# Moving the square and sum behind two RMS norms from GpSimd and VectorE to ACT

## The chip, the core and the metric

The kernel runs on one core of a Trainium2 chip. The core has five engines that work side by side, each through its own queue in order: TensorE (PE in the profile) for matrix products, VectorE (DVE), ScalarE (ACT), GpSimd (POOL) and SyncE (SP), which here issues the DMAs. They meet only at semaphores. The metric is device time in microseconds of one execution; a kernel's figure is the median of its runs.

## The reference, cut to what matters

The input is 16 batches of 512 tokens with 128 features. Each token row is layer-normalised, and the result goes through two blocks whose outputs are added to the input:

```
xn  = layernorm(x)
x   = x + attention(xn) + ffn(xn)

ffn(src):
  sa     = rope_attention(src)                     # 16 heads of 8
  x1     = rmsnorm(src + sa, norm1_w)
  shared = swiglu(x1 @ W_shared_in) @ W_shared_out
  routed = sum over 8 experts of (swiglu(x1 @ W1_shared) @ W2[e]) * gate[:, e]
  return rmsnorm(x1 + shared + routed, norm2_w)

rmsnorm(x, w) = x * rsqrt(mean(x * x, axis=-1) + 1e-6) * w
```

The change is in `mean(x * x)` of the two `rmsnorm` calls. Everything is float32.

## The kernel before, in words

A batch is four tiles of 128 tokens; a tile has its tokens on the 128 partitions. The kernel is a software pipeline over batches, written out by hand. For each `b` from -1 to 18 every engine runs `even(b)` and then `odd(b)`. A step has 64 quarters: 16 heads by four tiles of queries. In each quarter TensorE makes one `score` matmul of one attention and one `shift` matmul of the other, VectorE takes the row maximum of the scores (line 864), and ACT takes the exponential of the shifted scores (line 718, `weigh`). Every fourth quarter TensorE also multiplies weights by values (line 603, `value`). Score and shift results go through three PSUM banks each: `score` of quarter t waits until VectorE has reduced quarter t - 3, `shift` of quarter t until ACT has done the exponential of quarter t - 3.

All other products share one further PSUM bank, `side_ps`. The tables `EVEN` and `ODD` (lines 63 to 68) say at which quarter TensorE does which of these side jobs, behind that quarter's score and shift. A side job waits until the bank has been freed by whoever read the job before (`side_free`). The table `AT` (line 76) and the function `after` say at which quarter ACT and VectorE do their part. In an even step the jobs in question are: `x1T` at quarter 3 (copied out by ACT at 3), `max_rope1` at quarter 5 (a transpose of row maxima, copied out by ACT at 5 as `max_rows`, line 727), `v1` at quarter 8 (line 655, copied by ACT). In an odd step: `y_rope` at quarter 40, which VectorE adds into `x1` at quarter 43 (line 880), `exp7` at 46 (line 682), mixed by VectorE at 46 and 47 (lines 904 and 909), and `max_rope0` at 50.

The two RMS norms run late behind their batch. `out_sb` of batch b - 3 is finished in an even step: GpSimd adds its two halves (`join`, line 1157), squares them into the tile `square` (line 1195), which lies in the memory of `tanh`; VectorE sums each tile's rows at quarter 5 (`mean_square`, line 928, `AT["square_out"]`); GpSimd makes the reciprocal root (`root`), ACT scales the rows at quarter 16 (`scale`, line 748), GpSimd multiplies by the norm's weights. `x1` of batch b - 1 goes the same way in an odd step: square on GpSimd (line 1207) after the addition at quarter 43, sum on VectorE at quarter 45 (`AT["square_x1"]`), scaling on ACT at quarter 53. The root and what follows wait on the semaphore `summed`. Since `square` lies in `tanh`, ACT's first tanh of a step waits on `summed` too.

The out norm is live in 16 steps, 14 of them with a full set of exponentials beside it and 13 (b = 3 to 15) with a `v1` behind it; the x1 norm runs in 16 odd steps, 15 of them (b = 1 to 15) beside attention work.

Of the kernel before, what the change touches and what calls it, by code (L numbers as in the profile page):

```python
# [86 lines left out]
def live(b, lag):  # L87

    return not isinstance(b, int) or 0 <= b + lag < B
# [33 lines left out]
def cnt(b, lag, per, k):  # L123

    return b * per + (lag * per + k)


def need(eng, semaphore, value):

    if not isinstance(value, int) or value > 0:  # L130
        eng.wait_ge(semaphore, value)
# [32 lines left out]
def layer_kernel(nc, x, wq, wkcT, wk, wvcT, wvp, wvr, wo, w_up, w_out, w2, w_gate, bias, norms, consts, out):  # L164
    ctx = ExitStack()
    with ctx:
# [3 lines left out]
        def sem(name):  # L170
            return ctx.enter_context(nc.semaphore(name))
# [75 lines left out]
        rms = sb("rms", [128, 2, NT])  # L247
        x1T = sb("x1T", [128, S])
        tanh = sb("tanh", [128, S])
        square = tanh[:, :].rearrange("p (t c) -> p t c", t=NT)  # L250
        others = sb("others", [128, NT, 128])
        hidden = sb("hidden", [128, 4, S])
        logits = sb("logits", [128, NT, NL])
# [60 lines left out]
        inv_done = sem("inv_done")  # L314
        res_landed = sem("res_landed")
        res_moved = sem("res_moved")
        squared = sem("squared")
        summed = sem("summed")
        mean_done = sem("mean_done")
        rms_done = sem("rms_done")  # L320
# [388 lines left out]
        def _(act):  # L709
# [28 lines left out]
            def copy_side(b, job, dst):  # L738
                if live(b, LAG[job]):
                    full(act, b, job)  # L740
                    act.activation(dst, bank(b, job), ACT.Copy).then_inc(free(b, job), 1)

            def scale(b, dst, which, lag):

                if live(b, lag) and b + lag < B - 1:
                    act.wait_ge(rms_done, norms_done(b, lag, which) + 1)
                    for tile in range(NT):
                        scaling = act.activation(dst[:, tile, :], dst[:, tile, :], ACT.Copy,
                                                 scale=rms[:, which, tile:tile + 1])
                    scaling.then_inc(rms_used[which], 1)  # L750
# [20 lines left out]
            def even(b):  # L771
                for t in range(UNIT):
                    weigh(b, -1, ROPE, t)
                    if t == AT["scale_out"]:
                        scale(b, out_sb, 1, -3)
                    if t == after("even", "x1T", AT["act_x1T"]):
                        copy_side(b, "x1T", x1T[:, :])
                    if t == after("even", "max_rope1", AT["act_max_rope1"]):
                        copy_max(b, "max_rope1")
                    part(b, 0, t, "q_rope", AT["hi0"], ROPE, roped[:, 0, :], q_parts, True)  # L780
                    part(b, 0, t, "k_rope", AT["hi1"], ROPE, roped[:, 1, :], k_parts, True)
                    for n in range(4):
                        if t == after("even", f"up{n}", AT["act_up"]) and live(b, -2):
                            full(act, b, f"up{n}")
                            if n:
                                taken(act, b, f"up{n - 1}")
                            else:
                                need(act, summed, norms_done(b, -1, 0))
                            act.activation(tanh[:, :], bank(b, f"up{n}"), ACT.Tanh, scale=0.5).then_inc(tanh_done, 1)  # L789
                    if t == AT["copy1"]:  # L790
                        copy_o(b, "o_plain1")
                    part(b, 0, t, "q_rope", AT["mid0"], ROPE, q_rest[:, :], q_parts, False)
                    part(b, 0, t, "k_rope", AT["mid1"], ROPE, k_rest[:, :], k_parts, False)
                    if t == after("even", "max_plain0", AT["act_max_plain0"]):
                        copy_max(b, "max_plain0")
                    if t == AT["z"] and live(b, -2):
                        act.wait_ge(route, cnt(b, -2, ROUTE_A + ROUTE_B, ROUTE_A))
                        act.activation(ez[:], z[:], ACT.Exp).then_inc(z_exp, 1)
                    if t == AT["copy0"]:
                        copy_o(b, "o_rope0")  # L800
                    for n in range(2):
                        if t == after("even", f"v{n}", AT["act_v"]) and live(b, 0):
                            for a in range(2):
                                need(act, v_placed[a], cnt(b, 0, 2, 2))
                            copy_side(b, f"v{n}", v_stage[:, 2 * n:2 * n + 2, :, :].rearrange("p t a c -> p (t a c)"))

            def odd(b):
                for t in range(UNIT):
                    weigh(b, 0, PLAIN, t)
                    if t == AT["scale_x1"]:  # L810
                        scale(b, x1, 0, -1)
                    if t == after("odd", "max_plain1", AT["act_max_plain1"]):
                        copy_max(b, "max_plain1")
                    if t == after("odd", "xnT", AT["act_xnT"]):
                        copy_side(b, "xnT", xnT[:, :])
                    part(b, 1, t, "q_plain", after("odd", "q_plain", AT["act_q_plain"]), PLAIN, bank(b, "q_plain"), q_parts, True)
                    part(b, 1, t, "q_plain", after("odd", "q_plain", AT["act_q_plain_2"]), PLAIN, q_rest[:, :], q_parts, False)
                    part(b, 1, t, "k_plain", after("odd", "k_plain", AT["act_k_plain"]), PLAIN, bank(b, "k_plain"), k_parts, True)
                    part(b, 1, t, "k_plain", after("odd", "k_plain", AT["act_k_plain_2"]), PLAIN, k_rest[:, :], k_parts, False)
                    if t == AT["copy1"]:  # L820
                        copy_o(b, "o_rope1")
                    if t == after("odd", "max_rope0", AT["act_max_rope0"]):
                        copy_max(b, "max_rope0")
                    if t == AT["copy0"]:
                        copy_o(b, "o_plain0")
                    if t == UNIT - 1 and b == -1:
                        for gh in range(2):
                            for term in range(TERMS):
                                if gh == 0 and term in (0, 2, 5):
                                    act.wait_ge((hi_done, mid_done, lo_done)[K_PART[term]][PLAIN], 2)  # L830
                                for ab in range(2):
                                    place_term(act, PLAIN, gh, term, ab, False)
# [10 lines left out]
        def _(dve):  # L843
# [79 lines left out]
                    dve.wait_ge(res_moved, 16 * B)  # L923
                    dve.tensor_tensor(dst[:], dst[:], res_old[:], ALU.add).then_inc(final_done, 1)

            def mean_square(b, which, lag):
                dve.wait_ge(squared, norms_done(b, lag, which) + 1)
                dve.tensor_reduce(sums[:, which, :], square, AX.X, ALU.add).then_inc(summed, 1)

            def even(b):  # L930
                for t in range(UNIT):
                    maximum(b, PLAIN, t)
                    if t == AT["square_out"] and live(b, -3):
                        mean_square(b, 1, -3)
                    if t == AT["scale_out"] and b - 3 == B - 1:
                        last_norm(out_sb, 1, scaled, B)
                    if t == after("even", "gates", AT["dve_gates"]) and live(b, -2):
# [46 lines left out]
            def odd(b):  # L984
                for t in range(UNIT):
# [18 lines left out]
                    if t == after("odd", "y_rope", AT["dve_y_rope"]) and live(b, -1):  # L1004
                        dve.wait_ge(old_landed, cnt(b, -1, 16, 16))
                        taken(dve, b, "shared_out")
                        add_side(b, "y_rope", x1[:], xn_old[:])
                    if t == AT["square_x1"] and live(b, -1):
                        mean_square(b, 0, -1)
                    if t == AT["scale_x1"] and b - 1 == B - 1:  # L1010
                        last_norm(x1, 0, x1_done, B)
                    for n, job in enumerate(("q_rope", "k_rope")):
# [11 lines left out]
        def _(pool):  # L1024
# [167 lines left out]
            def square_out(b):  # L1192
                if live(b, -3):
                    join(b)
                    pool.tensor_tensor(square, out_sb[:], out_sb[:], ALU.mult).then_inc(squared, 1)

            def finish(b):
                if live(b, -3) and b - 3 < B - 1:
# [1 line left out]
                    pool.wait_ge(scaled, cnt(b, -3, 1, 1))  # L1200
                    pool.wait_ge(res_moved, cnt(b, -3, 16, 16))
                    pool.tensor_tensor(out_sb[:], out_sb[:], res_old[:], ALU.add).then_inc(final_done, 1)

            def square_x1(b):
                if live(b, -1):
                    taken(pool, b, "y_rope")
                    pool.tensor_tensor(square, x1[:], x1[:], ALU.mult).then_inc(squared, 1)

            def spread_of_x(b):
                if live(b, 1):  # L1210
# [31 lines left out]
            def odd(b):  # L1242
                clip(b, 0)
                split_max(b, "max_plain1")
                clip(b, 1)
                clip(b, 2)
                clip(b, 3)
                clip(b, 4)
                third(b, 1, PLAIN, 0, q_rest, q_parts)
                clip(b, 5)  # L1250
                third(b, 1, PLAIN, 1, k_rest, k_parts)
                clip(b, 6)
                divide(b, ROPE)
                clip(b, 7)
                clip(b, 8)
                clip(b, 9)
                split_max(b, "max_rope0")
                square_x1(b)
                clip(b, 10)
                place_v(b, ROPE)  # L1260
                root(b, -1, 0)
                clip(b, 11)
                clip(b, 12)
                norm_weight(b, x1, 0, -1, x1_done)
                clip(b, 13)
                clip(b, 14)
# [56 lines left out]
```

## Time and profile before

| | us |
|---|---|
| median of 3 runs | 1905.19 (1902.2 to 1907.93) |
| profiled execution | 1911.27 |
| its span, first to last instruction | 1909.3 |
| PE busy | 1789.6 (94%) |
| DVE busy | 1646.5 (86%) |
| ACT busy | 1312.8 (69%) |
| POOL busy | 1075.1 (56%) |

The busy times are of the whole span and of one profiled execution. The page cuts the span into 40 slices; TensorE is at nine tenths or more in nearly all of them, VectorE at eight or nine tenths. A part of the page follows the chain of work that ended last, from the last instruction back to whatever released it. Timelines list an engine's instructions in order; neighbours of one line are merged, and the number in brackets is the idle time in front with the instruction that ended it. Instructions on one engine overlap by a little, so a start can lie ahead of the end before it. `PEld` is TensorE's weight load.

### The profile page before, as it was taken

To read this page: it belongs to the slowest core of one execution; us is meant where nothing else is said; L and a number is where in the kernel's file an instruction comes from. 1 tells how busy PE (TensorE), PEld (TensorE's weight loads), DVE (VectorE), ACT (ScalarE), POOL (GpSimd) and SP (SyncE) were. 2 spreads that over 40 slices of the span, in tenths; PEclk is the share of its full clock that TensorE was granted. 3 is DMA by queue.
4 is the path that set the end of the run, shared out by engine and by line. 5 is a ranking of instruction groups with operands and counts; after the bars stand their busy time and mean duration, and the time that the engine had idled before them with its cause. 6 is when DMAs were issued, how large, how long until landed. Compare 5 with 4: busy or idle time off the path is not lost.

```text
span 1909.3 us, 33382 instructions
## 1 busy us (share of the span) xinstructions
PE 1789.6 (94%) x10244; PEld 528.7 (28%) x10244; DVE 1646.5 (86%) x3134; ACT 1312.8 (69%) x2575; POOL 1075.1 (56%) x1452
## 2 busy tenths in 40 slices
PE   5998899999999999999999999999999999999986
PEld 1222222322222232222223222222322222232233
DVE  4998799989899999999999899899989998998534
ACT  1387676768677676877767687676768777676730
POOL 3464746556474655657465565746556574663613
PEclk9999899999999999999999999999999999999997
DMA  4122221212222121222213122221312222121110
GB/s 125 34 66 71 64 78 57 84 57 73 69 58 83 53 88 57 73 72 59 83 53 89 56 73 71 59 83 52 89 57 73 72 59 81 53 80 53 36 35 17
DMA packets 120250, 126.30 MB, mean 66 GB/s; under 512 B 35196, under 2 KB 86780, under 8 KB 119932
## 3 DMA queue, kind: packets, MB, share of 16 engines
q1 hardware_dynamic: 119112, 123.39, 21.7%
q8 instruction: 81, 1.33, 0.3%
q10 hardware_dynamic: 960, 0.79, 0.2%
q14 instruction: 97, 0.79, 0.1%
HBM read 29.11 MB, written 22.02 MB: 27 GB/s over the span
## 4 chain that ended last, share of the span: by engine, by line
PE 54%; DVE 26%; SPq 9%; issue 5%; DMA 4%; ACT 2%; POOL 1%; POOLq 0%; DVEq 0%; ACTq 0%
DVE negmax L864 17%; PE score_ps L569 16%; PE o_ps L603 14%; PE side_ps L682 10%; SPq L413 7%; PE side_ps L669 3%; PE side_ps L651 2%; PE side_ps L655 2%; PE side_ps L639 1%; PE shift_ps L584 1%; DVE hidden L946 1%; DVE roped L1017 1%; DMA res_old<-res_new 1%; DVE hidden L952 1%; PE side_ps L674 1%
## 5 line engine op out<-in xcount | busy, mean ns | idle before, releaser
L718 ACT ACTIVATE weights<-shift_ps 128x512 f32<-128x512 f32 x2048 | 1107.6, 601 | 417.4 <-PE shift_ps L584 378.4
L864 DVE TENSOR_REDUCE negmax<-score_ps 128x1 f32<-128x512 f32 x2048 | 1293.8, 681 | 102.3 <-PE score_ps L569 97.3
L569 PE MATMUL score_ps<-kt,qt 48*128 48x512 bf16 x2048 | 662.0, 393 | 50.7 <-DVE negmax L864 39.6
L584 PE MATMUL shift_ps<-qt,kt 51*128 51x512 bf16 x2048 | 652.2, 387 | 10.0 <-ACT weights L718 5.3
L1096 POOL TENSOR_SCALAR weights<-weights 128x2048 f32<-128x2048 f32 x256 | 484.5, 1893 | 286.2 <-ACT weights L718 271.5
L603 PE MATMUL o_ps<-weights,vt 128*32 128x512 f32 x4096 | 551.3, 611 | 2.3 <-POOL weights L1096 2.0
L569 PEld LDWEIGHTS score_ps<-kt,qt 48*128 48x128 bf16 x2048 | 145.0, 94 | 812.8 <-DVE negmax L864 695.1
L682 PE MATMUL side_ps<-w_sb,hidden 128*128 128x512 f32 x448 | 222.2, 619 | 2.9 <-DVE x L880 2.9
L584 PEld LDWEIGHTS shift_ps<-qt,kt 51*128 51x128 bf16 x2048 | 148.0, 94 | 57.8 <-ACT weights L718 45.4
L669 PE MATMUL side_ps<-x1T,w_up_sb 128*128 128x512 f32 x242 | 136.1, 644 | 6.8 <-DVE hidden L952 3.0
L603 PEld LDWEIGHTS o_ps<-weights,vt 128*32 128x32 f32 x4096 | 81.3, 108 | 174.3 <-issue 162.0
L904 DVE SCALAR_TENSOR_TENSOR out_sb<-side_ps,gate,out_sb 128x128 f32<-128x128 f32 x224 | 77.6, 346 | 46.0 <-PE side_ps L682 45.1
L682 PEld LDWEIGHTS side_ps<-w_sb,hidden 128*128 128x128 f32 x448 | 76.0, 189 | 102.0 <-issue 53.5
L1175 POOL TENSOR_TENSOR headsT<-heads_raw,inv_wide 128x512 f32<-128x512 f32 x32 | 40.8, 1276 | 112.5 <-DMA inv_wide<-inv_rows 106.7
L1130 POOL TENSOR_TENSOR z<-sel,top 128x16 f32<-128x16 f32 x16 | 3.4, 215 | 142.0 <-DVE top L962 142.0
L651 PE MATMUL side_ps<-xnT,wq_sb 128*128 128x512 f32 x96 | 58.2, 691 | 2.8 <-DVE q_rest L996 1.4
L909 DVE SCALAR_TENSOR_TENSOR others<-side_ps,gate,others 128x128 f32<-128x128 f32 x168 | 57.6, 343 | 0.0
L727 ACT ACTIVATE max_rows<-side_ps 24x512 bf16<-24x512 bf16 x64 | 37.1, 579 | 27.1 <-PE side_ps L632 27.1
L736 ACT ACTIVATE o_sb<-o_ps 128x512 f32<-128x512 f32 x64 | 38.5, 601 | 19.8 <-PE o_ps L603 18.5
L1220 POOL TENSOR_SCALAR xn_new<-x_in,moments,ln_rstd 128x128 f32<-128x128 f32 x64 | 50.2, 796 | 1.7
L669 PEld LDWEIGHTS side_ps<-x1T,w_up_sb 128*128 128x128 f32 x242 | 36.1, 188 | 50.6 <-DVE hidden L946 24.0
L946 DVE SCALAR_TENSOR_TENSOR hidden<-tanh,side_ps 128x512 f32<-128x512 f32 x60 | 40.7, 678 | 9.6 <-ACT tanh L789 9.6
(141 smaller groups left out, 1396.5 us busy)
## 6 DMA issues: line engine op xcount, KB each, us to landing
qt<-q_parts SPq DMA_DIRECT2D x768, 32.0 KB
kt<-k_parts SPq DMA_DIRECT2D x744, 32.0 KB
o_rows<-o_sb SPq DMA_DIRECT2D x64, 256.0 KB, 2.0
swung<-turned SPq DMA_DIRECT2D x64, 128.0 KB, 3.0
heads_raw<-o_rows SPq DMA_DIRECT2D x64, 128.0 KB
inv_wide<-inv_rows SPq DMA_DIRECT2D x32, 256.0 KB, 3.3
x_in<-in_x_dram SPq DMA_DIRECT2D x16, 256.0 KB, 3.5
xn_mid<-xn_new SPq DMA_DIRECT2D x16, 256.0 KB, 3.3
```

Source lines behind the costliest of these rows:

```text
L413: eng.dma_start(to[a][row:row + 8, 4 * gh:4 * gh + 4, :], parts[a][c:128:4, part[t], :]).then_inc(qk_landed[a][gh], 16)
L569: pe.matmul(score_ps[:, score_bank(a, t), :], qt[a][row:row + HROWS, slot, 128 * tile:128 * tile + 128], kt[a][row:row + HROWS, slot, :], ...
L584: pe.matmul(shift_ps[:, shift_bank(a, t), :], kt[a][row:row + HROWS + MROWS, slot, 128 * tile:128 * tile + 128], qt[a][row:row + HROWS + M ...
L603: mm = pe.matmul(o_ps[32 * j:32 * j + 32, :], vt[a][:, tile, 4 * (quad // 2) + j, 16 * ab:16 * ab + 32], weights[:, 4 * (quad % 2) + j, ti ...
L651: pe.matmul(to, w, xnT[:, :], start=True, stop=True).then_inc(side_full[at], 1)
L669: pe.matmul(to, w_up_sb[:, w, :], x1T[:, :], start=True, stop=True).then_inc(side_full[at], 1)
L682: mm = pe.matmul(to, hidden[:, 2 + c, 128 * tile:128 * tile + 128], w2_sb[:, c, 512 * e:512 * e + 512], start=(c == 0), stop=(c == 1))
L718: act.activation(weights[:, i % 8, tile, :], shift_ps[:, shift_bank(a, t), :], ACT.Exp, scale=SCALE).then_inc(weighed, 1)
L864: dve.tensor_reduce(negmax[:, i // 8, tile, i % 8:i % 8 + 1], score_ps[:, score_bank(a, t), :], AX.X, ALU.max, negate=True).then_inc(max_t ...
L904: dve.scalar_tensor_tensor(out=out_sb[:, tile, :], in0=product(0), scalar=share_of(0), in1=out_sb[:, tile, :], op0=ALU.mult, op1=ALU.add)
L946: dve.scalar_tensor_tensor(out=hidden[:, n, :], in0=tanh[:, :], scalar=1.0, in1=bank(b, f"up{n}"), op0=ALU.add, op1=ALU.mult).then_inc(fre ...
L1096: pool.tensor_scalar(weights[:, i % 8], weights[:, i % 8], CEILING, FLOOR, ALU.min, ALU.max).then_inc(clip_pool, 1)
```

## The change

ACT squares a tile and gives its row sums in the same ACTIVATE (function Square, with `accum_out` into `sums`), four tiles per norm. GpSimd's squares and VectorE's sums go, and with them the semaphore `squared`. The squares themselves go to a tile of their own, so the tanh no longer waits on `summed`. ACT now waits itself: for `joined` (GpSimd's addition) in the even step and for VectorE's addition into `x1` in the odd one. The quarters stay 5 and 45; in the even step ACT does the squares behind the exponential of quarter 5 and ahead of its `max_rows` copy.

```diff
-        square = tanh[:, :].rearrange("p (t c) -> p t c", t=NT)
+        squares = sb("squares", [128, NT, 128])
...
+            def sum_squares(b, src, which, lag):
+
+                if live(b, lag):
+                    need(act, summed, norms_done(b, lag, which))
+                    if which == 0:
+                        taken(act, b, "y_rope")
+                    else:
+                        act.wait_ge(joined, cnt(b, lag, 1, 1))
+                    for tile in range(NT):
+                        summing = act.activation(squares[:, tile, :], src[:, tile, :], ACT.Square,
+                                                 accum_out=sums[:, which, tile:tile + 1])
+                    summing.then_inc(summed, 1)
...
             def even(b):
                 for t in range(UNIT):
                     weigh(b, -1, ROPE, t)
+                    if t == AT["square_out"]:
+                        sum_squares(b, out_sb, 1, -3)
...
-                            else:
-                                need(act, summed, norms_done(b, -1, 0))
                             act.activation(tanh[:, :], bank(b, f"up{n}"), ACT.Tanh, scale=0.5).then_inc(tanh_done, 1)
...
             def odd(b):
                 for t in range(UNIT):
                     weigh(b, 0, PLAIN, t)
+                    if t == AT["square_x1"]:
+                        sum_squares(b, x1, 0, -1)
...
-            def mean_square(b, which, lag):
-                dve.wait_ge(squared, norms_done(b, lag, which) + 1)
-                dve.tensor_reduce(sums[:, which, :], square, AX.X, ALU.add).then_inc(summed, 1)
...
-                    if t == AT["square_out"] and live(b, -3):
-                        mean_square(b, 1, -3)
...
-                    if t == AT["square_x1"] and live(b, -1):
-                        mean_square(b, 0, -1)
...
             def square_out(b):
                 if live(b, -3):
                     join(b)
-                    pool.tensor_tensor(square, out_sb[:], out_sb[:], ALU.mult).then_inc(squared, 1)
...
-            def square_x1(b):
-                if live(b, -1):
-                    taken(pool, b, "y_rope")
-                    pool.tensor_tensor(square, x1[:], x1[:], ALU.mult).then_inc(squared, 1)
...
-                square_x1(b)
```

## Rows read from the trace of the kernel before

**Rows 1.** The page: busy times, and the chain that ended last by engine.
```profile
PE 1789.6 (94%) x10244; PEld 528.7 (28%) x10244; DVE 1646.5 (86%) x3134; ACT 1312.8 (69%) x2575; POOL 1075.1 (56%) x1452
...
PE 54%; DVE 26%; SPq 9%; issue 5%; DMA 4%; ACT 2%; POOL 1%; POOLq 0%; DVEq 0%; ACTq 0%
```
**Rows 2.** Busy us by stretch: PE, PEld, DVE, ACT, POOL; granted clock, DMA.
```profile
1008.00:1031.00 23.00, 22.62 (x142) 7.07 (x140) 20.51 (x35) 20.35 (x43) 11.46 (x21) 1.00 0.26 81
980.00:1004.00 24.00, 22.58 (x138) 6.13 (x134) 22.82 (x45) 16.96 (x34) 21.10 (x19) 1.00 0.21 60
```
**Rows 3.** Groups by line and form: busy us, mean ns, idle before.
```profile
L718 ACT ACTIVATE weights<-shift_ps 128x512 f32<-128x512 f32 x2048 | 1107.6, 601 | 417.4 <-PE shift_ps L584 378.4 <-PE o_ps L603 35.8
...
L928 DVE TENSOR_REDUCE sums<-tanh 128x4 f32<-128x512 f32 x32 | 21.8, 682 | 9.0 <-POOL tanh L1195 7.9 <-POOL tanh L1207 1.1
...
L748 ACT ACTIVATE out_sb<-out_sb,rms 128x128 f32<-128x128 f32 x60 | 19.0, 390 | 0.0
...
L1195 POOL TENSOR_TENSOR tanh<-out_sb 128x512 f32<-128x512 f32 x16 | 16.6, 1039 | 1.3
...
L798 ACT ACTIVATE ez<-z 128x20 f32<-128x20 f32 x16 | 3.5, 219 | 25.8 <-POOL z L1130 25.8
...
L837 ACT ACT_TABLE_LOAD x1 | 1.3, 1283 | 0.7 <-PEq L1311 0.7
```
**Rows 4.** ACT's timeline, even step 9: start, length, work [idle before].
```profile
1009.85 0.60 ACT L741 ACTIVATE x1T<-side_ps 128x512 f32<-128x512 f32 x1
1010.34 1.08 ACT L718 ACTIVATE weights<-shift_ps 128x512 f32<-128x512 f32 x2
1011.29 0.58 ACT L727 ACTIVATE max_rows<-side_ps 24x512 bf16<-24x512 bf16 x1
```
**Rows 5.** TensorE's timeline, the same stretch.
```profile
1010.50 0.39 PE L632 MATMUL side_ps<-ident_bf,max_parts 128*24 128x128 bf16 x4
...
1012.67 1.13 PE L655 MATMUL side_ps<-wv_sb,xnT 128*128 128x256 f32 x4
```
**Rows 6.** The same copy and projection in even steps 3 and 15.
```profile
341.82 0.58 ACT L727 ACTIVATE max_rows<-side_ps 24x512 bf16<-24x512 bf16 x1
...
343.20 1.13 PE L655 MATMUL side_ps<-wv_sb,xnT 128*128 128x256 f32 x4
...
1682.22 0.58 ACT L727 ACTIVATE max_rows<-side_ps 24x512 bf16<-24x512 bf16 x1
...
1683.61 1.13 PE L655 MATMUL side_ps<-wv_sb,xnT 128*128 128x256 f32 x4
```
**Rows 7.** GpSimd's and VectorE's timelines, even step 9.
```profile
1008.86 1.27 POOL L1157 TENSOR_TENSOR out_sb<-out_sb,others 128x512 f32<-128x512 f32 x1
...
1011.37 0.68 DVE L928 TENSOR_REDUCE sums<-tanh 128x4 f32<-128x512 f32 x1
...
1014.16 1.89 DVE L864 TENSOR_REDUCE negmax<-score_ps 128x1 f32<-128x512 f32 x3 [0.32 <-PE score_ps L569]
...
1024.90 1.29 DVE L864 TENSOR_REDUCE negmax<-score_ps 128x1 f32<-128x512 f32 x2 [0.34 <-PE score_ps L569]
```
**Rows 8.** Timelines of TensorE, VectorE and ACT, odd step 8.
```profile
989.63 1.98 PE L682 MATMUL side_ps<-w_sb,hidden 128*128 128x512 f32 x4 [0.20 <-DVE x L880]
...
994.30 0.39 PE L569 MATMUL score_ps<-kt,qt 48*128 48x512 bf16 x1 [0.21 <-DVE negmax L864]
...
990.73 0.69 DVE L928 TENSOR_REDUCE sums<-tanh 128x4 f32<-128x512 f32 x1
991.33 0.68 DVE L864 TENSOR_REDUCE negmax<-score_ps 128x1 f32<-128x512 f32 x1
991.93 0.34 DVE L904 SCALAR_TENSOR_TENSOR out_sb<-side_ps,gate,out_sb 128x128 f32<-128x128 f32 x1
...
988.87 1.57 ACT L718 ACTIVATE weights<-shift_ps 128x512 f32<-128x512 f32 x3 [0.17 <-PE shift_ps L584]
992.00 0.60 ACT L718 ACTIVATE weights<-shift_ps 128x512 f32<-128x512 f32 x1 [1.56 <-PE shift_ps L584]
```

More of the change, by code:

```diff
@@ L316, in layer_kernel @@
         res_moved = sem("res_moved")
-        squared = sem("squared")
         summed = sem("summed")
```

## The prediction

> **What bounds the kernel now.** I read the page's busy times and its chain of waits first, then busy times by stretch, then the groups by line and form for durations, then each engine's timeline around the two places that the change touches. TensorE is busy for 94% of the span and VectorE for 86%; the chain that ended last lies 54% on TensorE, 26% on VectorE and 2% on ACT [rows 1]. So ACT, at 69%, is no bound on average. The average hides where the new work lands. One batch takes some 112 us. In the 23 us after an even step begins, ACT is busy 20.35 us and TensorE 22.62; in the 24 us around the end of an odd step it is VectorE that is full, 22.82 us, and ACT has 7 us free [rows 2]. The two stretches have to be costed separately: the square of `out_sb` sits in the first, that of `x1` in the second.
>
> **What is removed.** Per batch, two squares on GpSimd of 1.04 us each and two sums on VectorE, 32 in all at 682 ns [rows 3]. In a run of VectorE work one such instruction takes a place of 0.60 us: the sum starts at 990.73 and the next reduction at 991.33 [rows 8].
>
> **What is added.** Eight ACTIVATEs per batch, in two bursts of four, each 128x128 out of SBUF with an accumulator output. The trace has no ACTIVATE that accumulates, so I bound a burst, A, from both sides. The two forms without a pointer operand are 601 ns for 512 elements and 219 ns for 20 [rows 3]; the line through them gives 0.30 us for 128. Neighbours on ACT overlap by about 0.1 us: the second ACTIVATE of the pair at 1010.34 ends at 1011.42, and the copy behind it starts at 1011.29 [rows 4]. If the accumulator costs nothing, A = 4 x (0.30 - 0.10) = 0.8 us. If reading it out is a small instruction of its own after each tile, priced like the smallest ACTIVATE of the trace (0.22), and overlaps on one side only, A = 4 x (0.30 + 0.22 - 0.10) = 1.7 us. If each tile costs as much as the in-place scaling of a 128x128 tile (0.39 [rows 3]) plus that 0.22, without overlap, A = 2.4 us. I take 1.7: a sum over 128 elements has to be finished before it can be written to `sums`, so I expect a separate readout.
>
> The Trainium skill (ScalarE: Activation LUTs, section What ACT_TABLE_LOAD costs) prices an ACTIVATE with immediates at 186 ns + 0.833 ns per element, with 93 ns of overlap back to back; by it 512 elements are 612 ns, where the trace has 601. It names an accumulator output and gives it no price; by that rule alone a burst would be 0.8 us, which is the first rival below. Its section Rules for kernel authors advises VectorE rather than ScalarE for multiplications, which speaks against the change in the stretch where ACT is full.
>
> **The even burst, on the path.** ACT works through one queue in order. At quarter 5 of an even step it now does: the exponentials of quarters 4 and 5, then the four squares, then the copy `max_rows`<-`side_ps`. That copy frees the only side bank, and TensorE, in order too, wants the bank at quarter 8 for the v projection (line 655). Before, the copy ends at 1011.87 and the projection starts at 1012.67, 0.80 us later [rows 4, 5]. In the first and the last of the steps 3 to 15, 13 in number, the same distance is 0.80 and 0.81 us [rows 6]. TensorE needs about 0.05 us after such a release: the copy of `x1T` ends at 1010.45 and the next transposes start at 1010.50 [rows 4, 5]. So 0.75 us of the burst is hidden and the rest stalls TensorE: 1.7 - 0.75 = 0.95 us. The new wait on `joined` adds nothing: GpSimd's sum ends at 1010.13 [rows 7], and ACT gets there at 1011.3.
>
> Queued behind the burst on ACT are the copy, the exponentials of quarters 6 to 8 and the q and v copies. TensorE's shift matmul of quarter t needs the exponential of quarter t - 3. After the stall these move together with TensorE (three exponentials at 0.48 us each against three score and shift pairs behind a projection of 1.13 us), so I charge the stall once. Does it come back later in the step? VectorE could only return it if VectorE were late, and it is early: after the removed sum it still waits 0.32 us for a score, and at 1024.90 again 0.34 us [rows 7]. For the same reason the 0.60 us that VectorE saves at 1011.37 brings nothing. 13 x 0.95 = 12.4 us lost.
>
> **The odd burst, hidden, and a gain.** At quarter 45 ACT has the three exponentials that start at 988.87 (quarters 44 to 46), then idles 1.56 us before 992.00 [rows 8]. The burst goes in behind the second, at about 989.84, and ends at 991.54; quarter 46 then ends near 992.1, and quarter 47 starts 0.02 us late. The wait for `x1` is over by then, since TensorE's product at 989.63 was itself released by it. Without that idle stretch the burst would delay the shift matmuls by its length less the two quarters of slack; up to A = 1.7 it costs nothing, above that a further idle spell behind it still takes up part.
>
> Here the removed sum lies on VectorE's full stretch. The reduction of quarter 46 moves up by 0.60 us, but the mix behind it, at 991.93, needs the product that starts at 989.63 and lasts 1.98 us, so until 991.61 [rows 8]. It can move up by about 0.3 us, and with it the score matmul of 994.30, which waited 0.21 us for VectorE. 15 odd steps x 0.3 = 4.5 us gained.
>
> **The rest.** GpSimd loses 2 x 1.04 us per batch; it is busy 1075 of 1909 us and not on the path, so that is worth nothing in the middle. In the last steps a square and a sum in a row (1.04 + 0.68 = 1.72 us) become a burst of 1.7: nothing, give or take 2 us.
>
> **Sum.** 12.4 - 4.5 = +7.9 us on the profiled execution's 1911.27 us (span 1909.3), which is 6.1 us above the median of the three runs. On the median: 1905.19 + 7.9 = 1913.
>
> **Rivals.**
> *The accumulator is nearly free.* A = 0.8 us: 13 x 0.05 - 4.5 = -3.9 us, 1901. For it: the ACTIVATE reads each element once anyway. Against: four results have to reach `sums`. Up to A = 1.5 us (13 x 0.75 - 4.5 = +5.3) the time stays within the noise.
> *VectorE sets the pace (the faster side).* The chain has 26% on VectorE. If the path through the odd stretch lets the whole 0.60 us go, 15 x 0.60 = 9 us, and if the even copy has room that I don't see, 1896; if the even sums count as well, 13 x 0.60 more, 1888. It decides as soon as A is under 0.75 us and the product at 989.63 moves up with VectorE. Against: the idle spells of VectorE in the even stretch.
> *A dear accumulator.* A = 2.4: 13 x 1.65 = 21.5 us, less the 4.5: +17, 1922.
> *Square needs another activation table.* One table load, of 1.28 us, is in the whole trace, though Exp, Tanh and Copy alternate [rows 3]; if Square had a table of its own each burst would hold two loads, A = 1.7 + 2.6 = 4.3: 13 x 3.55 + 15 x about 1.8 - 4.5 = +69, 1974. Nothing in the trace speaks for it.
>
> **Chances.** What three runs of this kernel can tell from no change is about 0.3%, 5.7 us. Forecast with A from 1.5 to 2.5 us (including the dear accumulator): 0.62, in nearly all of it slower. Cheap accumulator, within 0.3%: 0.23. VectorE's pace, faster: 0.11. Table: 0.04. That makes faster 0.11, within 0.26 (with the lower edge of the forecast), slower 0.63. The range 1902 to 1925 takes in A from 0.8 to 2.5 us and leaves out the pace rival and the table.
>
> **What would show it.** Right: a wait of the v projection (line 655) or its weight load on ACT's `max_rows` copy, some 13 times about 1 us; four ACTIVATEs and their readouts taking 1.5 to 2 us before that copy; in the odd stretch VectorE's mix starting where the product ends, and no wait of shift matmuls there. Wrong: a burst under 1.2 us, or an unchanged 0.8 us between copy and projection; TensorE's stall won back before the end of the even step; a second table load.

## The result, and the profile after

The changed kernel takes 1911.41 us (median of 17 runs, 1907.98 to 1919.14), the kernel before 1907.29 beside it (median of 17 runs as well). The ratio is taken from the fast runs alone, which leaves out one run of 8847.79 us of the kernel before. It is 1.0033, with a 95% interval of 1.0022 to 1.0044: slower by about 6 us, where the two medians differ by 4.1. Forecast were 7.9 us on the three runs known then, 1913. The direction came out, and the size roughly; the terms of the sum did not, as the profile shows.

The first thing to look up is the unknown of the forecast, the length of a burst. The groups by line and form of the changed kernel (busy us, mean ns, idle before) have the new work in two rows per norm:

```profile
L751 ACT ACTIVATE squares<-out_sb 128x128 f32<-128x128 f32 x64 | 19.0, 313 | 22.6 <-POOL out_sb L1163 22.6
...
L751 ACT ACTIVATION_READ_ACCUMULATOR squares<-out_sb 128x1 f32 x64 | 13.1, 205 | 0.0
...
L851 ACT ACT_TABLE_LOAD x1 | 1.3, 1283 | 0.7 <-PEq L1310 0.7
```

So the one ACTIVATE of the change runs as two instructions: the readout of the accumulator is an instruction of its own, 205 ns. And there is still one table load in the whole execution, which ends the table rival. ACT's timeline in even step 9, where [rows 4] had the copy right behind the exponentials:

```profile
1009.54 0.60 ACT L717 ACTIVATE weights<-shift_ps 128x512 f32<-128x512 f32 x1
1010.02 0.32 ACT L751 ACTIVATE squares<-out_sb 128x128 f32<-128x128 f32 x1
1010.22 0.21 ACT L751 ACTIVATION_READ_ACCUMULATOR squares<-out_sb 128x1 f32 x1
1010.31 0.32 ACT L751 ACTIVATE squares<-out_sb 128x128 f32<-128x128 f32 x1
...
1011.18 0.57 ACT L726 ACTIVATE max_rows<-side_ps 24x512 bf16<-24x512 bf16 x1
```

A tile takes 0.29 us from start to start and the burst 1010.02 to 1011.18, 1.16 us: both the square and its readout overlap with the instruction behind them. TensorE's timeline at the same place, beside [rows 5], and its waits (total us, times, longest):

```profile
1011.81 1.13 PE L654 MATMUL side_ps<-wv_sb,xnT 128*128 128x256 f32 x4 [0.34 <-ACT max_rows L726]
1012.87 0.39 PE L568 MATMUL score_ps<-kt,qt 48*128 48x512 bf16 x1
```
```profile
PE shift_ps L583 <- ACT weights L717: 7.1, 26, 1.3
PE side_ps L654 <- ACT max_rows L726: 4.4, 13, 0.3
```

The v projection now waits for the copy, 0.06 us behind its end at 1011.75 where there were 0.80 us, and it does so exactly 13 times. The burst's 1.16 us less 0.75 makes 0.41 us per step, of which 0.34 shows as idle time: the projection starts 0.73 us behind the score matmul ahead of it (1011.08 to 1011.81), and 0.32 us behind it where no burst is in the way (1009.03 to 1009.35 in e7, below). The same hand-over in steps 3 and 15, against [rows 6], is the copy at 340.85 and at 1680.30:

```profile
340.85 0.57 ACT L726 ACTIVATE max_rows<-side_ps 24x512 bf16<-24x512 bf16 x1
...
1680.30 0.57 ACT L726 ACTIVATE max_rows<-side_ps 24x512 bf16<-24x512 bf16 x1
```

Now the odd step, against [rows 8], on VectorE and TensorE:

```profile
988.47 1.88 DVE L878 TENSOR_REDUCE negmax<-score_ps 128x1 f32<-128x512 f32 x3
990.63 0.35 DVE L918 SCALAR_TENSOR_TENSOR out_sb<-side_ps,gate,out_sb 128x128 f32<-128x128 f32 x1 [0.28 <-PE side_ps L681]
```
```profile
988.61 1.98 PE L681 MATMUL side_ps<-w_sb,hidden 128*128 128x512 f32 x4 [0.21 <-DVE x L894]
...
992.60 0.39 PE L631 MATMUL side_ps<-ident_bf,max_parts 128*24 128x128 bf16 x4
993.02 0.39 PE L568 MATMUL score_ps<-kt,qt 48*128 48x512 bf16 x1
```

With the sum gone, VectorE itself waits 0.28 us for the product: the mix starts 0.04 us behind its end at 990.59. From the start of the product to the score matmul of quarter 51 it is 4.41 us (988.61 to 993.02), where it was 4.67 (989.63 to 994.30): 0.26 us gained. On ACT the burst lies at 988.83 to 989.99 in idle time, as foreseen.

These two terms give 13 x 0.41 - 15 x 0.26 = 5.3 - 3.9 = +1.4 us. The other 5 us lie in a place that the forecast had at nothing. At the copy of step 15 the changed kernel is still 1.9 us ahead of the one before (1680.30 against 1682.22 in [rows 6]), and at the transposes of quarter 5 of step 16 it is 1.4 ahead:

```profile
1790.82 0.39 PE L632 MATMUL side_ps<-ident_bf,max_parts 128*24 128x128 bf16 x4 [0.15 <-ACT x1T L741]
```
```profile
1789.41 0.39 PE L631 MATMUL side_ps<-ident_bf,max_parts 128*24 128x128 bf16 x4 [0.15 <-ACT x1T L740]
```

The first line is of the kernel before, the second of the changed one. At the end the changed kernel is 7.6 us behind (span 1916.9 against 1909.3), so it loses 9.0 us from there on. That is this pair of executions; both lie above the medians of their kernels (1919.02 and 1911.27 us). (The steps from 3 to 15 even come out 0.95 us shorter in this pair of executions, where the two terms make them 1.8 longer; the runs of one kernel spread over more than that, so I read the terms from the waits at their places and not from such differences.) The timelines of TensorE and ACT in step 16, the last even step with exponentials, and below them the same shift matmul in the kernel before:

```profile
1790.27 1.06 PE L602 MATMUL o_ps<-weights,vt 128*32 128x512 f32 x8
1791.27 0.39 PE L583 MATMUL shift_ps<-qt,kt 51*128 51x512 bf16 x1
1792.93 1.34 PE L583 MATMUL shift_ps<-qt,kt 51*128 51x512 bf16 x3 [1.28 <-ACT weights L717]
1794.20 1.82 PE L602 MATMUL o_ps<-weights,vt 128*32 128x512 f32 x8
...
1790.65 0.31 ACT L751 ACTIVATE squares<-out_sb 128x128 f32<-128x128 f32 x1 [0.31 <-POOL out_sb L1163]
```
```profile
1793.74 0.39 PE L584 MATMUL shift_ps<-qt,kt 51*128 51x512 bf16 x1 [0.15 <-ACT weights L718]
```

and busy times by stretch (PE, PEld, DVE, ACT, POOL, then granted clock, DMA share, GB/s):

```profile
1790.00:1800.00 10.00, 8.54 (x34) 3.10 (x32) 0.20 (x1) 6.03 (x18) 2.57 (x8) 0.72 0.09 31
1800.00:1810.00 10.00, 10.00 (x27) 1.53 (x26) 1.37 (x2) 4.86 (x12) 0.65 (x3) 0.50 0.00 1
1810.00:1820.00 10.00, 10.00 (x33) 2.17 (x32) 2.11 (x5) 6.30 (x14) 1.95 (x3) 0.76 0.15 44
```

In this step there are no scores and no v projection between the shift matmuls, so TensorE comes to the shift of quarter 9 sooner and stands still for 1.28 us behind the burst, where it was 0.15 us before. The burst itself waits 0.31 us for GpSimd's sum. From about 1794 on the granted clock is 0.50 for some 20 us, that is 1.2 in place of 2.4 GHz. Eight value matmuls took 1.06 us before the drop and take 1.82 in it. In the kernel before, the first 20 of these 30 us read, at full clock:

```profile
1790.00:1800.00 10.00, 9.70 (x56) 3.09 (x54) 1.57 (x3) 8.17 (x17) 5.58 (x14) 1.00 0.08 30
1800.00:1810.00 10.00, 10.00 (x42) 2.50 (x42) 2.80 (x6) 8.57 (x20) 1.48 (x2) 1.00 0.12 41
```

The theory to be tested has three parts: a stall of 0.41 us in 13 even steps, a gain of 0.26 us in 15 odd steps, and a wait in step 16 with a drop in the clock behind it. The rival is that the steady steps make all of the difference and the drop is chance.

### The profile page after: what moved, and what is told of

Read it like the earlier page. It is cut to its first block, busy times and chain, and to the rows that moved or that the text cites. A ratio compares the mean times of both kernels' runs of the same rounds, so it can differ in the third digit from the quotient of the medians.

```text
span 1916.9 us, 33589 instructions
## 1 busy us (share of the span) xinstructions
PE 1795.4 (94%) x10244; PEld 531.7 (28%) x10244; DVE 1628.6 (85%) x3102; ACT 1343.9 (70%) x2831; POOL 1042.4 (54%) x1420
## 4 chain that ended last, share of the span: by engine, by line
PE 57%; DVE 24%; SPq 8%; issue 4%; ACT 4%; DMA 3%; POOL 1%; POOLq 0%; ACTq 0%; DVEq 0%
PE score_ps L568 16%; DVE negmax L878 16%; PE o_ps L602 15%; PE side_ps L681 11%; SPq L412 7%; PE side_ps L668 4%; PE side_ps L650 2%; PE side_ps L654 2%; PE side_ps L638 2%; ACT weights L717 1%; PE shift_ps L583 1%; DVE hidden L954 1%; DVE roped L1023 1%; PE side_ps L673 1%; DVE hidden L960 1%
## 5 line engine op out<-in xcount | busy, mean ns | idle before, releaser
L960 DVE SCALAR_TENSOR_TENSOR hidden<-hidden,side_ps 128x512 f32<-128x512 f32 x61 | 41.4, 679 | 12.3 <-PE side_ps L668 12.1
```

Source lines behind the costliest of these rows:

```text
L960: dve.scalar_tensor_tensor(out=hidden[:, n, :], in0=hidden[:, n, :], scalar=0.5, in1=bank(b, f"down{n}"), op0=ALU.mult, op1=ALU.mult).then ...
```

## Experiments

Each is timed beside the kernel before on the same chip; ratios are to that. The first four share a chip and their runs of the kernel before, and so do the last four.

| kernel | median us | ratio, 95% interval |
|---|---|---|
| changed kernel, again (e1) | 1911.28 | 1.0042, 1.0024 to 1.0060 |
| step 16's burst later (e2) | 1908.30 | 1.0016, 1.0004 to 1.0027 |
| even norm alone on ACT (e3) | 1917.93 | 1.0076, 1.0060 to 1.0093 |
| odd norm alone on ACT (e4) | 1903.01 | 0.9991, 0.9980 to 1.0003 |
| even burst behind the copy (e5) | 1915.07 | 1.0051, 1.0028 to 1.0074 |
| even burst twice (e6) | 1931.94 | 1.0141, 1.0125 to 1.0157 |
| even burst at quarter 16 (e7) | 1900.84 | 0.9974, 0.9962 to 0.9987 |
| changed kernel, third time (e8) | 1914.24 | 1.0044, 1.0031 to 1.0057 |

**The changed kernel again (e1, and e8 beside the last three).**

> The changed kernel once more, for the spread of its profiles. Theory T (three parts: +0.41 us in each of 13 even steps = +5.3, -0.26 us in each of 15 odd steps = -3.9, and a wait of TensorE of about 1.3 us in step 16, after which the granted clock drops to half for some 20 us in some executions, at about +8 us): 1.002 to 1.005 of the kernel before, single runs in two clusters some 8 us apart; in the profile even stalls of 0.41 us as in the first profile, and half clock near 1795 us present or absent. Rival R (all of the difference is in the steady steps, the drop in clock is chance): 1.003, one cluster.

> The changed kernel on this chip, as the base for the other three, and a third profile of it: 1.002 to 1.005 of the kernel before; half clock near 1795 us or not.

1.0042 and 1.0044. The even stall is the same 13 times 0.34 us of idle in both profiles. The granted clock dips near 1795 us in all three profiles of this kernel, but by different amounts: over the stretch 1790 to 1830 us it is 0.74, 0.66 and 0.91 of full speed, against 1.00 before. The row of e1, whose profiled execution is the longest of this kernel with 1926.33 us, and that of e8:

```profile
1790.00:1830.00 40.00, 38.06 (x130) 9.18 (x126) 4.82 (x10) 23.24 (x54) 9.76 (x20) 0.66 0.10 33
```
```profile
1790.00:1830.00 40.00, 38.07 (x174) 10.94 (x173) 6.89 (x16) 30.08 (x66) 14.07 (x39) 0.91 0.14 46
```

In e1 single runs reach from 1907.87 to 1926.33; they are spread out, and the two clusters that I expected are not there. The loss in the last steps is of varying size. From the transposes of quarter 5 of step 16 to the last instruction the three profiles take 127.5, 130.6 and 121.6 us, the kernel before 118.5. The wait is the same in all three (1.28, 1.29 and 1.28 us); with two levels of the clock, the means of 0.74, 0.66 and 0.91 over 40 us are some 21, 27 and 7 us at the lower one. The losses of 9.0, 12.1 and 3.1 us go with that length, not with the wait itself.

**Step 16 alone (e2).**

```diff
-                    if t == AT["square_out"]:
+                    if t == (11 if b == B else AT["square_out"]):
                         sum_squares(b, out_sb, 1, -3)
```

> As the changed kernel, but in the last full even step (16), and there alone, ACT does its squares at quarter 11 in place of quarter 5. T: TensorE no longer waits 1.3 us in that step and the clock stays whole; the steady steps keep +5.3 - 3.9 = +1.4 us, so 1.000 to 1.0015 of the kernel before and no runs 8 us above the others. R: the same ratio as the changed kernel, 1.003.

1.0016, just above the range: the move of one burst out of sixteen brings back 0.26% (1.0042 to 1.0016), about 5 us by the ratios and 3 by the medians; the intervals of e1 and e2 still touch. What is left, 0.16% or 3 us, holds the +1.4 us of the steady terms (0.07%) inside its interval. TensorE's wait in step 16 shrinks from 1.28 to 0.16 us, the clock stays whole, and the tail from those transposes on is back at 117.9 us:

```profile
1793.65 0.39 PE L583 MATMUL shift_ps<-qt,kt 51*128 51x512 bf16 x1 [0.16 <-ACT weights L717]
```
```profile
1790.00:1830.00 40.00, 39.37 (x205) 12.05 (x208) 8.10 (x17) 32.89 (x73) 12.63 (x36) 1.00 0.14 46
```

The rival falls: its 1.003 lies above the interval, and the steady steps make the smaller part of the difference.

**Each half alone (e3 and e4).** In e3 the odd norm goes back to GpSimd and VectorE, in e4 the even one, each with a tile of its own for the square. These are the lines of e3; in e4 it is the call at `square_out` that goes:

```diff
+            def mean_square(b, which, lag):
+                dve.wait_ge(squared, cnt(b, lag, 1, 1))
+                dve.tensor_reduce(sums[:, which, :], square[:], AX.X, ALU.add).then_inc(summed, 1)
...
-                    if t == AT["square_x1"]:
-                        sum_squares(b, x1, 0, -1)
```

> Only the even norm (out_sb) on ACT; the square and sum of x1 stay on GpSimd and VectorE (with a tile of their own for the square). T: +5.3 us from the 13 stalls plus the tail, 1.004 to 1.007 of the kernel before; in the profile 0.41 us of stall before the v projection and VectorE's sum back in the odd step, with no gain at quarter 51. R (the even stall is won back): 1.000 to 1.003.

> Only the odd norm (x1) on ACT; the square and sum of out_sb stay on GpSimd and VectorE (square in a tile of its own). T: 15 x 0.26 = 3.9 us faster, 0.998 of the kernel before, no stall at the v projection, no half clock near 1795 us. Rival (the burst in the odd step costs what the sum gave): 1.000.

e3: 1.0076, or 14 us, a little above the range. Its profile has the 13 stalls of 0.34 us and again a lower clock in the last steps (0.87 over 1790 to 1830 us). 5.3 us are the stalls. The tail does not make the other 9: in the profiled execution (1918.28 us, near the median) the wait in step 16 is 1.01 us, and from the transposes on it takes 120.3 us, 1.9 more than before. Where the rest lies is not shown. e4: 0.9991, about 2 us faster. It has no wait at the v projection and a clock of 1.00 over 1790 to 1830 us. The interval holds both the 0.998 of the theory and the 1.000 of its rival, so the time alone doesn't decide; the odd gain rests on the timelines above, on e7 and on the length of a step, at the end of this section. Together the two halves make 1.0067, where the whole change is 1.0042 in e1; the intervals leave room for that.

**Behind the copy (e5).** In the same quarter, with the squares taken from their place ahead of the copy and put behind it:

```diff
                         copy_max(b, "max_rope1")
+                        sum_squares(b, out_sb, 1, -3)
```

> As the changed kernel, but in the even step ACT does the squares behind the copy of the row maxima, in the same quarter 5. If the side bank alone is what the burst delays, the v projection starts on time and the even stall is gone: 5.3 us less than the changed kernel. My theory: the exponentials of quarters 6 to 8 are then 1.16 us late, and the shift matmul of quarter 11 had 0.77 us to spare for the last of them, so TensorE waits 0.4 us there instead, on the exponentials: the same time as the changed kernel within 2 us.

1.0051 with an interval of 0.46%: no better than the changed kernel, as my theory had it. TensorE's timeline shows the wait in its new place:

```profile
1015.03 1.13 PE L654 MATMUL side_ps<-wv_sb,xnT 128*128 128x256 f32 x4
...
1016.53 0.38 PE L568 MATMUL score_ps<-kt,qt 48*128 48x512 bf16 x1
1016.87 0.39 PE L583 MATMUL shift_ps<-qt,kt 51*128 51x512 bf16 x1
```

The v projection starts 0.81 us behind the copy again. But the shift matmul of quarter 11 starts 0.34 us behind its score, where the two used to start together: it waits for the exponential of quarter 8, which now stands behind the burst. It is not one copy that is late; ACT's queue has some 0.75 us to spare at this place, whichever instruction is taken last. In step 16 the wait is 0.82 us, and the clock falls here too (0.79 over 1790 to 1830 us).

**Twice (e6).**

```diff
                         act.wait_ge(joined, cnt(b, lag, 1, 1))
+                        for tile in range(NT):
+                            act.activation(squares2[:, tile, :], src[:, tile, :], ACT.Square,
+                                           accum_out=sums2[:, tile:tile + 1])
```

> As the changed kernel, with the even burst done twice (the first time into tiles that nothing reads). The burst grows from 1.16 to 2.33 us; if 0.75 us of it is hidden and the rest stalls TensorE, each of 13 steps stalls 1.57 us in place of 0.41: +15 us on the changed kernel, plus what step 16 adds, 1.010 to 1.013 of the kernel before. Rival (part of the stall is won back in VectorE's stretch): under +8 us on the changed kernel.

1.0141, a little above the range. Against e8, with the same runs of the kernel before, that is 0.97%, 18 us; 13 x 1.17 are 15, and step 16 has a longer wait as well (2.17 us). TensorE's waits give the rule at a second length of the burst:

```profile
PE side_ps L656 <- ACT max_rows L728: 19.6, 13, 1.5
...
1020.70 1.13 PE L656 MATMUL side_ps<-wv_sb,xnT 128*128 128x256 f32 x4 [1.51 <-ACT max_rows L728]
```

13 times 1.51 us of idle in place of 0.34: the added 1.17 us goes through to TensorE one for one and none comes back within the step. None of these 13 waits is followed by a fall of the clock: it is 1.00 in the 20 us around each of them, as in the row below around the wait at 1020.70. Behind the wait of step 16 it does fall (0.91 over 1790 to 1830 us).

```profile
1016.00:1036.00 20.00, 18.33 (x115) 6.00 (x113) 15.70 (x27) 19.69 (x54) 8.32 (x15) 1.00 0.19 61
```

**Where ACT has room (e7).** The even burst takes the scaling's place at quarter 16, the scaling goes to quarter 25, and GpSimd makes the root in a gap in which it waited for VectorE's router maximum:

```diff
-..."square_out": 5, "scale_out": 16,
+..."square_out": 16, "scale_out": 25,
...
                     then(tt(sel0[:], sel0[:], sel1[:], ALU.add))
+                    root(b, -3, 1)
...
-                root(b, -3, 1)
+                if live(b, -3) and not live(b, -2):
+                    root(b, -3, 1)
```

> As the changed kernel, but the even burst goes to quarter 16, where ACT did the scaling of out_sb; the scaling goes to quarter 25, and GpSimd makes the root between the two halves of its wait for the router's maximum. ACT's queue up to quarter 16 is then as long as before the change. My theory: no stall at the v projection, none in step 16, the odd gain stays: 15 x 0.26 = 3.9 us faster than the kernel before, 0.998, about 7 to 8 us faster than the changed kernel. Rival (ACT is too full anywhere in the even step): 1.001 to 1.003.

0.9974: 5 us faster than the kernel before; the interval ends below 1, and that of the changed kernel (e8) begins above it. The v projection is on time (1009.35, 0.80 us behind the copy), the clock stays whole (1.00 over 1790 to 1830 us), and ACT does the squares in a place that already held a burst of the same length:

```profile
1016.79 0.60 ACT L717 ACTIVATE weights<-shift_ps 128x512 f32<-128x512 f32 x1 [0.37 <-PE shift_ps L583]
1017.29 0.30 ACT L751 ACTIVATE squares<-out_sb 128x128 f32<-128x128 f32 x1
...
1024.63 1.27 ACT L760 ACTIVATE out_sb<-out_sb,rms 128x128 f32<-128x128 f32 x4
```

**The terms in the length of a step.** At the start of an even step a score matmul waits about 0.83 us for VectorE in every kernel; from one such place to the next is one batch, an even and an odd step. Here are the two of steps 3 and 4, before and in e4:

```profile
334.38 0.39 PE L569 MATMUL score_ps<-kt,qt 48*128 48x512 bf16 x1 [0.83 <-DVE negmax L864]
...
445.18 0.39 PE L569 MATMUL score_ps<-kt,qt 48*128 48x512 bf16 x1 [0.82 <-DVE negmax L864]
```
```profile
333.45 0.39 PE L570 MATMUL score_ps<-kt,qt 48*128 48x512 bf16 x1 [0.83 <-DVE negmax L878]
...
444.01 0.39 PE L570 MATMUL score_ps<-kt,qt 48*128 48x512 bf16 x1 [0.82 <-DVE negmax L878]
```

Single batches are up to 6 us longer than others of the same kernel, so the table takes the shortest of the twelve between steps 3 and 15:

| kernel | shortest batch, us | against before | by the terms |
|---|---|---|---|
| before | 110.80 | | |
| changed, three profiles | 110.96, 110.97, 110.93 | +0.13 to +0.17 | 0.41 - 0.26 = +0.15 |
| even norm alone (e3) | 111.23 | +0.43 | +0.41 |
| odd norm alone (e4) | 110.56 | -0.24 | -0.26 |
| behind the copy (e5) | 110.88 | +0.08 | 0.34 - 0.26 = +0.08 |
| burst twice (e6) | 112.11 | +1.31 | 1.57 - 0.26 = +1.31 |
| at quarter 16 (e7) | 110.53 | -0.27 | -0.26 |

So both steady terms show, each by itself, where the times of e3 and e4 leave them open. An undisturbed batch of e3 is longer by its stall alone, so its other loss lies elsewhere.

## Why the prediction was right, and where not

**The place and the wait: right.** The side bank, the copy behind the burst, 0.75 us hidden, 13 steps, one stall per step that doesn't come back: the waits show the 13, e6 shows that the burst's length goes through one for one, e5 that the same slack bounds ACT's queue by another instruction, and the shortest batches that the stall stays.

**The length of a burst: too large.** The step was "overlaps on one side only, A = 4 x (0.30 + 0.22 - 0.10) = 1.7 us". The square has 0.31 and the readout 0.205 us, near the 0.30 and 0.22 of the line and the smallest ACTIVATE; but both overlap, by about 0.11 us each, and A is 1.16. So the stall is 0.41 instead of 0.95 us, and the term 5.3 instead of 12.4 us. The separate readout, for which I had argued, is there. The rival of a free accumulator, at 0.8 us, lies 0.36 us below the measured burst, and my 1.7 lies 0.54 above it. By my own list a burst under 1.2 us was a sign of being wrong, and up to 1.5 us I had put the time within the noise. The Trainium skill (ScalarE: Activation LUTs, section What ACT_TABLE_LOAD costs) prices an ACTIVATE with immediates at 186 ns + 0.833 ns per element, which makes an estimate of 293 ns for the 128 elements of a square alone; the trace has 306 to 313.

**The odd step: right.** 0.26 us per step for "about 0.3 us", held by the product of TensorE as foreseen, and the burst fully in ACT's idle time. GpSimd's relief was worth nothing that shows.

**The last steps: wrong.** The step "nothing, give or take 2 us" counted only the square and sum in a row. I had treated step 16 as the end of the pipeline, though it has its 64 exponentials, and TensorE has no scores and no v projection there to fill the time until the next of them. The wait of 1.28 us and the low clock behind it cost about 5 us by e2. That the wait on GpSimd's sum adds nothing held in the steady steps and not here, where it is 0.31 us.

So the total was right by luck: an overpriced stall stood in for an omitted tail. 5.3 - 3.9 + 5 = 6.4 us stand against 12.4 - 4.5 + 0 = 7.9, and 0.33% or 6.3 us were measured. What stays open: why e3 loses some 9 us beyond its stalls, of which its tail shows about 2, and what sets the length of the fall of the clock.

## What to carry to other kernels

Moving work to an engine that has room on average (ACT was busy for 69%) helps only where that engine's queue has slack; take the slack from the timeline at that quarter, for everything queued behind, and look for a quarter in which the engine already stands idle or holds something that can wait. Cost the first and last rounds of a pipeline separately: the neighbours that hide a wait in the middle are gone there. A right total is no proof of its terms; one experiment per term showed two that cancelled.

## What the runs showed of the hardware

An ACTIVATE with an accumulator output is followed by an ACTIVATION_READ_ACCUMULATOR of 198 to 205 ns on average; the pair takes 0.29 us per 128x128 float32 tile back to back, no more than the 0.29 us of the in-place scaling with a pointer operand (in e7 four start at 1024.63 and the next instruction at 1025.80).

A single wait of TensorE in step 16 stands ahead of a fall of the granted clock from 2.4 to 1.2 GHz in all six profiles that have one of 0.82 us or more there: the changed kernel three times (1.28, 1.29 and 1.28 us, with a mean clock of 0.74, 0.66 and 0.91 over 1790 to 1830 us), e3 (1.01 us, 0.87), e5 (0.82 us, 0.79) and e6 (2.17 us, 0.91). In the four kernels with at most 0.16 us there (before, e2, e4, e7) the clock is 1.00. The longest wait does not go with the longest fall, and three executions of one kernel with the same wait differ by 20 us in it.

A wait alone does not bring the fall: the 13 waits of 0.34 us in the steady steps of the changed kernel, and the 13 of 1.51 us in those of e6, leave the granted clock at 1.00 in the 20 us around each. The kernel before has a fall elsewhere, to 0.83 over 1730 to 1740 us, behind two waits of 0.72 and 1.05 us that end 1.4 us apart. What step 16 adds to the wait is not shown.
